# Attention over a conditioned sequence: one step numbering, side units in pieces, and more transposes through the DMA

## The chip, the cores and the metric

The kernel runs on one core of a Trainium2 chip. The metric is the time of one execution on the device, in microseconds, and the figure for a kernel is the median of its runs. Granted clock is the share of TensorE's 2.4 GHz that the chip allows; 0.5 is its other level, 1.2 GHz.

## The reference

Causal attention with one shared key and value head, 16 query heads, a batch of 2, 2048 positions, 512 features and head size 64, between two layer norms, added to its input:

```python
xn = layernorm(x, g_in)
q = (xn @ Wq).reshape(b, n, H, DH).transpose(0, 2, 1, 3) * DH ** -0.5
k, v = (xn @ Wkv)[..., :DH], (xn @ Wkv)[..., DH:]     # one null key and value in front of each
sim = einsum('bhid,bjd->bhij', q, k) + bias           # bias: (16, 2048, 2048) f32
attn = softmax(where(causal & mask, sim, -big))
out = einsum('bhij,bjd->bhid', attn, v)
return x + layernorm(out.reshape(b, n, H * DH) @ Wo, g_out)
```

## The kernel before, in words

The 2048 queries are cut into 16 **tiles** of 128 (t = 0 to 15). Tile t attends to its t + 1 blocks of 128 keys. A tile has 32 **rows**, one for each head and batch entry; row r belongs to head r // 2 and batch entry r % 2. A row's keys go in **groups** of up to four blocks, G of them: one in tiles 0 to 3, two in 4 to 7, three in 8 to 11, four in 12 to 15. One group of one row is a **step**.

For every row the work goes through these stations:

- TensorE: scores of 512 keys, two f16 products into one of two slots of `sp` (L682, L684), each of which waits for the bias addition two before it (`biased`).
- VectorE: adds the bias from `bs`, keeps the running minimum of the negated scores and writes the row into `ps` (L1152; four row slots). The bias of a head is loaded by SyncE (`load_bias`, L384) and its diagonal block is masked by GpSimd first (`edge`, L477). VectorE waits for the load at the first addition of a head and for the edge at the last addition of its first row.
- ScalarE: the exponential of a row (L831); in tiles from `TURN_FROM` on a small operation before it makes the shift (L828, `lifted`), and no scale 16384 is needed later.
- TensorE transposes P in f32, four blocks into one slot of `tp` (L696); ScalarE writes its f16 high half (L781, `p_high`), VectorE the low half (L941, `p_low`); TensorE then multiplies by V with three f16 products per block (L721, L723, L725).
- In tiles 8 to 15 (`TURN_FROM = 8`) keys 0 to 511 of every row go another way: GpSimd makes both halves in `hl` (`split`, L554 and L555, 128x512 each), SyncE issues one DMA transpose into `pt` (`turn_row`, L400), and this group is multiplied last in its row.

**Side units** run beside the steps: for the next tile x (two transposed units), q (eight units of 12 products), k (12), v (24); for the tile before att (four transposed units) and out (four of 24 products). All are `other(...)`: TensorE fills a slot of `tp` (L617, L628, L660), ScalarE takes the high half, VectorE the low half or the statistics. They share the numbering `unit_of` and the four slots with the P groups, and a unit is computed in one go at the end of a step.

Each engine runs its own unrolled list. TensorE in a step s transposes P of step s + 3 (`AHEAD`), computes a score product some 3 rows ahead (`scored`), and multiplies step s by V. VectorE in step s adds a bias, then makes the low half of step s + 3. Tiles are separate loops: the last three steps of a tile transpose nothing (`here`), `first()` issues three transposes at the start of the next, and `look_ahead` takes the first scores of the next tile.

The order of the other queues matters for the change:

- GpSimd, row r of tile t: first the edges of all heads h with 2h <= 32t + r + `edge_lead` (heads counted over all tiles; the lead is 10 in tiles 0 to 3, 6 in tiles 4 to 7, 4 after), then the split of row r + 2 if it is one of the DMA's, then at r % 8 == 2 the denominators of the last eight rows (L507, L516), at r % 8 == 5 the null key's shifts (L490) and the normalisation (L529, L533), at r = 3 the final rows of tile t - 2.
- SyncE, head h of tile t: all waiting transposes up to row 2h - 5, then the bias load of head h; at h = 7 also the store of tile t - 2, the residual of tile t - 1 and x of tile t + 2. The load waits for the additions of the head that held its slot: four heads back in tiles 0 to 7, two after.

Of the kernel before, what the change touches and what calls it, by code (L numbers as in the profile page):

```python
# [24 lines left out]
P = 128  # L25
# [3 lines left out]
EXP = 2 * CHUNK  # L29
AHEAD = 3  # L30
SCORES_AHEAD = 2
TP = 4
BODY = 8
TURN_FROM = 8
# [10 lines left out]
def cond_attention(nc, x, bias, cond, mask, g_in, null_bias, wq, wkv, wo, g_out, out):  # L45
# [11 lines left out]
    with ExitStack() as ctx:  # L57
# [75 lines left out]
        sp = ctx.enter_context(nc.psum_tensor("sp", [P, 2, CHUNK], F32))  # L133
# [31 lines left out]
        unit_free = sem("unit_free")  # L165
        scores_full = sem("scores_full")
# [29 lines left out]
        def blocks(t):  # L196
            return t + 1

        def groups(t):

            return [range(g, min(g + GROUP, t + 1)) for g in range(0, t + 1, GROUP)]

        def chunk(t, ck, width=CHUNK):

            return ck * width, min((ck + 1) * width, (t + 1) * P)

# [4 lines left out]
        def exps(t):  # L211

            return 1 if turned(t) else -(-(t + 1) * P // EXP)

        def lead(t):

            return 2 if len(groups(t)) == 1 or turned(t) else 1

        def scored(t):

            G = len(groups(t))
            return 3 * G + 1 if turned(t) else min(2 * G + SCORES_AHEAD, 3 * G + 1)

        def group_here(t, at):

            return (at + 1) % len(groups(t)) if turned(t) else at
# [5 lines left out]
        def on_pe(t, at):  # L232

            return not (turned(t) and group_here(t, at) == 0)

        def bias_slots(t):
            return 4 if 4 * (t + 1) * P <= 2 * N else 2

        def edge_lead(t):

            return {1: 10, 2: 6}.get(len(groups(t)), 4)
# [5 lines left out]

# [6 lines left out]
        COST = {"x": 4, "q": 12, "k": 12, "v": 10, "att": 4, "out": 24}  # L254
# [5 lines left out]


        number = {(0, *u): n for n, u in enumerate(PROLOGUE)}
        unit_of, pe_group, pe_step, turned_row, turned_step = {}, {}, [], {}, []
        beside, group_at, exp_at, bias_at = {}, {}, {}, {}
        u, ngroup, nexp = len(PROLOGUE), 0, 0
        uses = [0] * 4
        for t in range(QT):
            G = len(groups(t))
            beside[t] = []
            group_at[t], exp_at[t], bias_at[t] = ngroup, nexp, list(uses)  # L270
# [4 lines left out]
            start_at = 0 if t + 1 < QT else 3 * BODY * G // 2  # L275
            end_at, total, before = STEPS * G - AHEAD - scored(t) - 1, sum(COST[e[1]] for e in theirs), 0
            for e in theirs:
                beside[t].append((start_at + before * (end_at - start_at) // total, e))
                before += COST[e[1]]
            for f in range(-AHEAD, STEPS * G):  # L280
                if f + AHEAD < STEPS * G:
                    if on_pe(t, (f + AHEAD) % G):
                        unit_of[t, f + AHEAD] = u
                        pe_group[t, f + AHEAD] = len(pe_step)
                        pe_step.append(ngroup + f + AHEAD)
                        u += 1
                    else:
                        turned_row[t, (f + AHEAD) // G] = len(turned_step)
                        turned_step.append(ngroup + f + AHEAD)
                for at, e in beside[t]:  # L290
                    if at == f:
                        number[e] = u
                        u += 1
            ngroup += STEPS * G
            nexp += STEPS * exps(t)
            for k in range(bias_slots(t)):
                uses[k] += H // bias_slots(t)
        for n, e in enumerate(EPILOGUE):
            number[(QT - 1, *e)] = u + n

        def units_beside(t, it, f):

            x = BODY * len(groups(t)) * it + f
            return [e for at, e in beside[t] if at == x]


        def locate(t, it, f):

            G = len(groups(t))
            it, f = it + f // (BODY * G), f % (BODY * G)  # L310
            return it, f, f // G, f % G

        def here(it, f, t):

            return locate(t, it, f)[0] < TURNS

        def step_of(t, it, f):

            return BODY * len(groups(t)) * it + f

        def slot_of(t, it, f):

            return unit_of[t, step_of(t, it, f)] % TP

        def half_of(t, it, f):

            return pe_group[t, step_of(t, it, f)] % 4

        def group_of(t, it, f):
            return group_at[t] + BODY * len(groups(t)) * it + f  # L330

        def tile_loop(eng, t, first, turn):

            first()
            if t == 0:

                turn(0)
            for it in range(int(t == 0), TURNS):
                turn(it)

        def look_ahead(t, it, take, take_next):


            G = len(groups(t))
            ahead = AHEAD + scored(t)

            def at(f):
# [899 lines left out]
```

## Time and profile before

| | us |
|---|---|
| median of 3 runs | 2021.9 (2020.02 to 2026.28) |
| the profiled execution | 2029.59 |
| its span, first to last instruction | 2027.8 |
| mean granted clock | 0.979 |
| TensorE busy | 1769.5 (87%) |
| VectorE busy | 1651.8 (81%) |
| ScalarE busy | 1391.6 (69%) |
| GpSimd busy | 891.0 (44%) |
| bytes moved by the DMA | 251.97 MB, mean 124 GB/s |

Busy time is the time in which an engine had at least one instruction under way. A product on TensorE overlaps the next one, so the mean duration in a row is longer than what the product adds to the list; the distance between two starts shows what it holds. "a <- b" in a row of waits: the engine named first sat idle until the second one released it. In a stage row each engine's busy us stands with its count of instructions.

### The profile page before, as it was taken

The page shows a single profiled execution, that of the slowest core. Times are in us where ns is not written, and L with a number is a line of the kernel's source. Part 1 is how long each engine was busy: PE and PEld are TensorE (multiplying, and loading weights), DVE is VectorE, ACT ScalarE, POOL GpSimd, SP SyncE. Part 2 cuts the span into 40 slices and gives each one's busy share as a digit, 9 for nine tenths or more (in the row PEclk, how much of TensorE's full clock was granted, in tenths as well). Part 3 has the DMA queues.
Part 4 walks back from the last instruction along what each step waited for, and adds up shares of the span by engine and source line. Part 5 has one row for each costly group of instructions (what it writes and reads, how often), then busy time and mean ns, then how long its engine had stood idle before and what let it go on. Part 6 is the DMA issues. An engine that isn't in the chain of part 4 may idle for free.

```text
span 2027.8 us, 60418 instructions
## 1 busy us (share of the span) xinstructions
PE 1769.5 (87%) x22976; PEld 1408.6 (69%) x22976; DVE 1651.8 (81%) x4353; ACT 1391.6 (69%) x3085; POOL 891.0 (44%) x1264
## 2 busy tenths in 40 slices
PE   0688998889999988889898989899899989999996
PEld 0567787777787866667676667677677767776775
DVE  6787888788888878878887887888888888888884
ACT  1476777676767767776776776676676677767773
POOL 4054333232313146666564654545444454445443
PEclk9899999999999999999999999999999999999998
DMA  3123233232323238668797796667568556666662
GB/s 119 34 74 87 72 98 96 68 100 81 99 86 109 71 99 185 152 154 173 150 167 149 151 158 152 143 162 135 137 131 171 140 127 162 141 155 144 160 131 48
DMA packets 324736, 251.97 MB, mean 124 GB/s; under 512 B 276193, under 2 KB 282849, under 8 KB 321378
## 3 DMA queue, kind: packets, MB, share of 16 engines
q1 hardware_dynamic: 322448, 239.39, 50.5%
q10 hardware_dynamic: 2002, 8.73, 2.5%
q8 instruction: 184, 3.01, 0.6%
q14 instruction: 102, 0.84, 0.1%
HBM read 164.18 MB, written 8.39 MB: 85 GB/s over the span
## 4 chain that ended last, share of the span: by engine, by line
PE 50%; DVE 21%; issue 14%; ACT 10%; DMA 3%; POOL 1%; DVEq 1%; ACTq 0%; POOLq 0%
PE tp L617 17%; DVE ps L1152 12%; PE tp L696 10%; PE sp L682 7%; PE sp L684 6%; ACT pth L781 4%; PE op L721 3%; PE op L725 3%; PE op L723 3%; ACT ps L831 3%; DVE ptl L941 3%; DMA pt<-hl 2%; ACT qa L781 1%; DVE qa L941 1%; PE tp L660 1%
## 5 line engine op out<-in xcount | busy, mean ns | idle before, releaser
L781 ACT ACTIVATE pth<-tp 128x512 f16<-128x512 f32 (+3 forms) x1024 | 512.5, 512 | 228.4 <-PE tp L696 224.0
L941 DVE SCALAR_TENSOR_TENSOR ptl<-tp,pth 128x512 f16<-128x512 f32 (+3 forms) x1024 | 600.6, 587 | 64.3 <-ACT pth L781 61.8
L696 PE MATMUL tp<-ident,ps 128*128 128x128 f32 x3328 | 562.8, 283 | 20.4 <-ACT ps L831 18.8
L682 PE MATMUL sp<-k,qa 128*128 128x512 f16 (+3 forms) x1280 | 451.5, 353 | 117.4 <-DVE rowmin L1152 109.8
L1152 DVE CUSTOM_DVE_ANT_0 ps<-sp,bs,rowmin 128x512 f32<-128x512 f32 (+3 forms) x768 | 494.9, 644 | 62.3 <-DVE rowmin L1152 36.3
L684 PE MATMUL sp<-k,qb 65*128 65x512 f16 (+3 forms) x1280 | 451.7, 353 | 0.0
L831 ACT ACTIVATE ps<-ps,lifted 128x1152 f32<-128x1152 f32 (+7 forms) x256 | 417.4, 1630 | 8.3
L721 PE MATMUL op<-v,pth 128*128 128x64 f16 x3328 | 401.6, 194 | 9.5 <-DVE ptl L941 9.3
L725 PE MATMUL op<-v,ptl 128*128 128x64 f16 x3328 | 399.1, 193 | 0.0
L723 PE MATMUL op<-v,pth 128*128 128x64 f16 x3328 | 398.4, 193 | 0.0
L696 PEld LDWEIGHTS tp<-ident,ps 128*128 128x128 f32 x3328 | 369.8, 143 | 36.2 <-issue 15.6
L554 POOL CAST hl<-ps 128x512 f16<-128x512 f32 x256 | 156.5, 611 | 528.6 <-ACT ps L831 511.0
L721 PEld LDWEIGHTS op<-v,pth 128*128 128x128 f16 x3328 | 313.1, 99 | 105.0 <-DVE ptl L941 12.6
L1152 DVE CUSTOM_DVE_ANT_0 ps<-sp,bs,nsn 128x512 f32<-128x512 f32 (+3 forms) x512 | 354.9, 694 | 17.9 <-PE sp L684 5.7
L723 PEld LDWEIGHTS op<-v,pth 128*128 128x128 f16 x3328 | 303.9, 98 | 94.0 <-issue 2.7
L555 POOL TENSOR_TENSOR hl<-ps,hl 128x512 f16<-128x512 f32 x256 | 296.9, 1160 | 21.1
L725 PEld LDWEIGHTS op<-v,ptl 128*128 128x128 f16 x3328 | 300.9, 98 | 0.0
L682 PEld LDWEIGHTS sp<-k,qa 128*128 128x128 f16 x1280 | 126.8, 99 | 176.6 <-DVE rowmin L1152 157.0
L831 ACT ACTIVATE ps<-ps,rowmin 128x128 f32<-128x128 f32 (+7 forms) x256 | 197.8, 773 | 6.0 <-DVE rowmin L1152 5.9
L617 PE MATMUL tp<-xth,wqh 128*128 128x256 f16 x512 | 144.1, 281 | 46.3 <-DVE wql L941 21.0
L941 DVE SCALAR_TENSOR_TENSOR qa<-tp,qa 64x256 f16<-64x256 f32 x256 | 108.3, 423 | 80.5 <-ACT qa L781 77.2
L781 ACT ACTIVATE qa<-tp 64x256 f16<-64x256 f32 x256 | 96.9, 378 | 111.8 <-PE tp L617 109.4
(129 smaller groups left out, 3194.0 us busy)
## 6 DMA issues: line engine op xcount, KB each, us to landing
bs<-in_fside_16xSxS SPq DMA_DIRECT2D x16, 1024.0 KB, 5.4
bs<-in_fside_16xSxS SPq DMA_DIRECT2D x16, 960.0 KB, 5.4
bs<-in_fside_16xSxS SPq DMA_DIRECT2D x16, 896.0 KB, 5.0
bs<-in_fside_16xSxS SPq DMA_DIRECT2D x16, 832.0 KB, 4.9
bs<-in_fside_16xSxS SPq DMA_DIRECT2D x16, 768.0 KB, 4.9
bs<-in_fside_16xSxS SPq DMA_DIRECT2D x16, 704.0 KB, 5.2
bs<-in_fside_16xSxS SPq DMA_DIRECT2D x16, 640.0 KB, 4.5
bs<-in_fside_16xSxS SPq DMA_DIRECT2D x16, 576.0 KB, 4.3
```

The lines of the kernel that those rows point to most:

```text
L555: nc.gpsimd.tensor_tensor(low, p, high, ALU.subtract).then_inc(split_ready, 1)
L617: ins = nc.tensor.matmul(dst, a, m, start=i == 0, stop=i == len(pairs) - 1, skip_group_check=True)
L682: nc.tensor.matmul(dst, qa[:, t % 2, h, j % 2, :], k1[:, j % 2, a:e], start=True, stop=False, skip_group_check=True)
L684: nc.tensor.matmul(dst, qb[0:DH + 1, t % 2, h, j % 2, :], k2[0:DH + 1, j % 2, a:e], start=False, stop=True, skip_group_check=True).then_in ...
L696: ins = nc.tensor.transpose(tp[:, slot_of(t, it, f), i * P:(i + 1) * P], ps[:, j % ROWS, kb * P:(kb + 1) * P], ident[:, :])
L721: nc.tensor.matmul(dst, ph[:, a], v[:, kb, j % 2, 0, :], start=at == 0 and i == 0, stop=False, skip_group_check=True)
L723: nc.tensor.matmul(dst, ph[:, a], v[:, kb, j % 2, 1, :], start=False, stop=False, skip_group_check=True)
L725: ins = nc.tensor.matmul(dst, pl[:, a], v[:, kb, j % 2, 0, :], start=False, stop=last and kb == groups(t)[g][-1], skip_group_check=True)
L781: return nc.scalar.activation(dst, src, ACT.Copy, scale=scale)
L831: nc.scalar.activation(ps[:, j % ROWS, a:e], ps[:, j % ROWS, a:e], ACT.Exp, bias=most, scale=-1.0, accum_out=rsum[:, t % 2, c, j % 2, span ...
L941: return nc.vector.scalar_tensor_tensor(out=dst, in0=src, scalar=scale, in1=hi_half, op0=ALU.mult, op1=ALU.subtract)
L1152: nc.vector.tensor_tensor_reduce(ps[:, j % ROWS, a:e], sp[:, f % 2, 0:e - a], bias_row(t, j // 2, a, e), -1.0, least, ALU.add, ALU.min, ro ...
```

## The change

- One numbering of steps runs over all tiles. `steps` is the list of (row, group), with rows counted to 512; `turn_p`, `times_v`, `p_high`, `p_low`, `exp` and `scores` go by it, and `first`, `turn`, `look_ahead`, `here` are gone. Which scores are computed in a step is in `pieces_at`: up to 3.25 rows ahead of step s + 3 (4 rows in tiles 0 to 3).
- From tile 4 on (`APART_FROM`) side units have the slot 3 of `tp` for themselves, with semaphores `side_full`, `side_high`, `side_free`; P groups rotate over slots 0 to 2. A side unit's products are spread over the steps up to one step before the next unit's (`beside` holds (unit, lo, hi)), and a unit's first piece waits for the low half of the unit before (`side_free`). ScalarE and VectorE take it after the last piece.
- VectorE makes the low half of step s + 2 (`LOW_AHEAD`) from tile 4 on, not s + 3.
- `TURN_FROM` is 4. In tiles 4 to 7 the rows of batch entry 1 send keys 0 to 511 through GpSimd and the DMA (64 more rows, 256 fewer f32 transposes); all rows of these tiles use the lifted shift.
- The exponential of a row is issued when its first step is no further than s + 3 + `exp_ahead` (2, 3, 5, 6 steps for one to four groups).
- `edge_lead`, the order on GpSimd and the order on SyncE keep their rules, with `turned_row` now holding the new rows.

```diff
-SCORES_AHEAD = 2
+LOW_AHEAD = 2
-TURN_FROM = 8
+TURN_FROM = 4
+EVERY_FROM = 8
+APART_FROM = 4
+APART = TP - 1
...
+        def goes_by_dma(row):
+            t = row // STEPS
+            return turned(t) and (t >= EVERY_FROM or row % B == 1)
+        def products_of(row):
+            t, first = row // STEPS, GROUP if goes_by_dma(row) else 0
+            by_pe = [range(g, min(g + GROUP, t + 1)) for g in range(first, t + 1, GROUP)]
+            return by_pe + ([range(0, GROUP)] if goes_by_dma(row) else [])
...
         def edge_lead(t):
-            return {1: 10, 2: 6}.get(len(groups(t)), 4)
+            return 10 if t < 4 else 6 if t < 8 else 4
+        def exp_ahead(t):
+            return {1: 2, 2: 3, 3: 5, 4: 6}[per_row(t)]
+        def scores_ahead(t):
+            return 4.0 if per_row(t) == 1 else 3.25
...
+                apart.add(e)
+                number[e] = sides
+                sides += 1
+                room = max(1, start_at + before * (end_at - start_at) // total - at - 1)
+                for k in range(room):
+                    if k * cost // room < (k + 1) * cost // room:
+                        beside[at + k].append((e, k * cost // room, (k + 1) * cost // room))
...
 # SyncE
-                    while waiting and STEPS * waiting[0][0] + waiting[0][1] <= STEPS * t + 2 * h - 5:
+                    while waiting and waiting[0] <= STEPS * t + 2 * h - 5:
                         turn_row(waiting[1])
                         waiting = next(rows, None)
                     load_bias(t, h // 4, h % 4)
...
 # GpSimd, after the edges of this row
-                    ahead = divmod(STEPS * t + r + 2, STEPS)
-                    if ahead in turned_row:
-                        split(*ahead)
+                    if STEPS * t + r + 2 in turned_row:
+                        split(STEPS * t + r + 2)
...
 # TensorE
+                if lo == 0:
+                    if (t, kind, i) not in apart:
+                        unit(n)
+                    elif n == 0:
+                        eng.wait_ge(unit_free, apart_unit)
+                    else:
+                        eng.wait_ge(side_free, n)
...
+            for step in range(BEGIN, len(steps)):
+                if step + AHEAD in pe_group:
+                    turn_p(step + AHEAD)
+                for q in pieces_at[step]:
+                    if pieces[q][0] % STEPS == 0 and pieces[q][1] == 0:
+                        queries_ready(tile_of(pieces[q][0]))
+                    scores(q)
+                if step >= 0:
+                    times_v(step)
+                for (t, kind, i), lo, hi in beside[step]:
+                    other(t, kind, i, lo, hi)
```

## Rows read from the trace of the kernel before

**Rows 1.** The page, part 1: busy time of each engine.

```profile
PE 1769.5 (87%) x22976; PEld 1408.6 (69%) x22976; DVE 1651.8 (81%) x4353; ACT 1391.6 (69%) x3085; POOL 891.0 (44%) x1264
```

**Rows 2.** Timeline of ScalarE (start, duration): first exponentials of tiles 4 and 8.

```profile
314.35 0.83 ACT L831 ACTIVATE ps<-ps,rowmin 128x640 f32<-128x640 f32 x1 [0.38 <-DVE rowmin L1152]
...
732.05 1.26 ACT L831 ACTIVATE ps<-ps,lifted 128x1152 f32<-128x1152 f32 x1
```

**Rows 3.** Stages: length, busy PE, PEld, DVE, ACT, POOL, clock, DMA share, GB/s.

```profile
314.30:408.40 94.10, 81.30 (x1045) 67.95 (x1042) 76.93 (x240) 64.86 (x178) 28.35 (x50) 1.00 0.27 84
...
613.10:732.10 119.00, 111.07 (x1436) 90.33 (x1434) 102.14 (x244) 86.88 (x181) 26.95 (x48) 0.99 0.26 82
732.10:857.40 125.30, 107.08 (x1432) 84.06 (x1428) 99.00 (x295) 87.25 (x207) 79.49 (x107) 0.99 0.73 159
...
314.30:732.10 417.80, 381.27 (x4884) 315.56 (x4881) 354.81 (x954) 301.49 (x709) 109.80 (x193) 1.00 0.28 87
```

**Rows 4.** Waits, 732 to 1994 us: us in total, times, longest.

```profile
PE sp L682 <- DVE rowmin L1152: 88.3, 163, 2.2
...
DVE ptl L941 <- ACT pth L781: 52.3, 93, 2.3
...
DVE yhalf L1116 <- ACT y L781: 44.4, 32, 2.8
DVE qa L941 <- ACT qa L781: 41.9, 48, 3.0
...
PE op L721 <- DMA pt<-hl: 10.8, 2, 6.6
...
PE tp L617 <- DVE atl L941: 6.9, 8, 1.3
```

**Rows 5.** Stretches: a turn; the sum of seven turns; of seven inside.

```profile
1461.00:1475.00 14.00, 9.76 (x112) 7.48 (x109) 10.23 (x26) 8.62 (x19) 5.04 (x8) 0.88 0.53 143
...
sum 98.00, PE 71.14 PEld 52.76 DVE 73.91 ACT 61.22 POOL 46.91; mean PE 10.16 PEld 7.54 DVE 10.56 ACT 8.75 POOL 6.70
...
sum 98.00, PE 91.53 PEld 71.49 DVE 83.77 ACT 72.84 POOL 49.15; mean PE 13.08 PEld 10.21 DVE 11.97 ACT 10.41 POOL 7.02
```

**Rows 6.** Timeline of TensorE in tile 6: a transposed group and what follows.

```profile
564.71 0.63 PE L696 MATMUL tp<-ident,ps 128*128 128x128 f32 x4
565.17 0.38 PE L682 MATMUL sp<-k,qa 128*128 128x512 f16 x1
```

**Rows 7.** Groups by form, whole span: busy, mean ns, idle before.

```profile
L941 DVE SCALAR_TENSOR_TENSOR ptl<-tp,pth 128x512 f16<-128x512 f32 x640 | 439.4, 687 | 56.9 <-ACT pth L781 55.3
```

**Rows 8.** Timeline of GpSimd in tiles 7 and 8: edges, a split, a denominator's product.

```profile
648.24 0.29 POOL L477 TENSOR_SCALAR_AFFINE_SELECT bs<-bs 128x128 f32<-128x128 f32 x1 [5.31 <-DMA bs<-in_fside_16xSxS]
...
804.28 0.29 POOL L477 TENSOR_SCALAR_AFFINE_SELECT bs<-bs 128x128 f32<-128x128 f32 x1 [0.84 <-DMA bs<-in_fside_16xSxS]
804.78 0.61 POOL L554 CAST hl<-ps 128x512 f16<-128x512 f32 x1 [0.21 <-ACT ps L831]
805.48 1.16 POOL L555 TENSOR_TENSOR hl<-ps,hl 128x512 f16<-128x512 f32 x1
...
816.14 1.04 POOL L516 TENSOR_TENSOR nullv<-pn,nv 128x512 f32<-128x512 f32 x1
```

**Rows 9.** Timeline of SyncE's queue in tiles 7 and 8.

```profile
644.32 0.34 SPq L384 DMA_DIRECT2D bs<-in_fside_16xSxS  x1
...
798.12 0.42 SPq L384 DMA_DIRECT2D bs<-in_fside_16xSxS  x1
...
806.66 1.24 SPq L400 DMA_TRANSPOSE pt<-hl  x1
```

**Rows 10.** DMA issues, us to landing: tile 4, tile 7, one load behind a transfer (803.4:805.3).

```profile
bs<-in_fside_16xSxS SPq DMA_DIRECT2D x12, 320.0 KB, 3.3
...
bs<-in_fside_16xSxS SPq DMA_DIRECT2D x12, 512.0 KB, 3.8
...
bs<-in_fside_16xSxS SPq DMA_DIRECT2D x1, 576.0 KB, 4.4
```

More of the change, by code:

```diff
@@ new lines, in cond_attention, with tile_of, keys, on_pe @@
+        first_step.append(len(steps))
+        def tile_of(row):
+            return row // STEPS
+        def keys(step):
+            row, at = steps[step]
+            return products_of(row)[at]
+        def on_pe(step):
+            row, at = steps[step]
+            return not (goes_by_dma(row) and at == per_row(tile_of(row)) - 1)
+        pe_group, pe_step, turned_row, turned_step = {}, [], {}, []
+        for step, (row, at) in enumerate(steps):
+            if on_pe(step):
+                pe_group[step] = len(pe_step)
+                pe_step.append(step)
+            else:
+                turned_row[row] = len(turned_step)
+                turned_step.append(step)
@@ new lines, in cond_attention @@
+        BEGIN = -AHEAD - 1
+        pieces_at = {step: [] for step in range(BEGIN, len(steps))}
+        piece = 0
+        for step in range(BEGIN, len(steps)):
+            row, at = steps[min(max(step + AHEAD, 0), len(steps) - 1)]
+            done = row + (at + 1) / per_row(tile_of(row)) if step > BEGIN else 0
+            while piece < len(pieces):
+                theirs = pieces[piece][0]
+                part = (pieces[piece][1] // CHUNK + 1) / len(row_adds[theirs])
+                if theirs >= int(done) + ROWS or theirs + part > done + scores_ahead(tile_of(row)):
+                    break
+                pieces_at[step].append(piece)
+                piece += 1
@@ L251, in cond_attention @@
+        assert piece == len(pieces)
         BESIDE = [("x", 0), ("x", 1)] + [("q", i) for i in range(8)] + [
@@ L262, in cond_attention @@
         number = {(0, *u): n for n, u in enumerate(PROLOGUE)}
[L263 to L266, printed above, removed]
+        apart = set()
+        unit_of, beside = {}, {step: [] for step in range(BEGIN, len(steps))}
+        units, sides = len(PROLOGUE), 0
         for t in range(QT):
-            G = len(groups(t))
-            beside[t] = []
-            group_at[t], exp_at[t], bias_at[t] = ngroup, nexp, list(uses)
             theirs = ([(t + 1, *e) for e in PROLOGUE] if t + 1 < QT else []) + (
@@ L280, in cond_attention @@
[L280 to L293, printed above, removed]
@@ new lines, in cond_attention @@
+                for k in range(room):
+                    if k * cost // room < (k + 1) * cost // room:
+                        beside[at + k].append((e, k * cost // room, (k + 1) * cost // room))
+        for step in range(-AHEAD, len(steps)):
+            if step + AHEAD in pe_group:
+                if step + AHEAD >= first_step[STEPS * APART_FROM] and APART_FROM not in unit_of:
+                    unit_of[APART_FROM] = units
+                unit_of["p", step + AHEAD] = units
+                units += 1
+            for e, lo, hi in beside[step]:
+                if e not in apart:
+                    number[e] = units
+                    units += 1
@@ L307, in locate @@
[L307 to L330, printed above, removed]
@@ L1177, in _ @@
             norm_x(1)
-            for t in range(QT):
-                G = len(groups(t))
-                if t == 0:
-                    for n in range(scored(0)):
-                        add_bias(0, 0, n)
-                def first():
-                    for f in range(AHEAD):
-                        p_low(t, 0, f)
-                        add_bias(t, 0, scored(t) + f)
-                    if t > 1:
+            next_low = 0
+            for step in range(BEGIN, len(steps)):
+                for q in pieces_at[step]:
+                    add_bias(pieces[q][3])
+                row, at = steps[max(step, 0)]
+                while next_low < len(steps) and next_low <= step + (
+                        AHEAD if tile_of(row) < APART_FROM else LOW_AHEAD):
+                    if on_pe(next_low):
+                        p_low(next_low)
+                    next_low += 1
+                if step < 0:
+                    continue
+                t, r = tile_of(row), row % STEPS
+                if at == 0:
+                    if r == 0 and t > 1:
@@ L1215, in _ @@
-                tile_loop(eng, t, first, turn)
+                    if t == 0 and r < 2 * BODY and r % 2 == 1:
+                        if r < BODY:
+                            wo_maxes(r // 2)
+                        else:
+                            wo_low(r % BODY // 2)
+                for e, lo, hi in beside[step]:
+                    if hi == COST[e[1]]:
+                        other(*e)
             norm_y(QT - 2)
```

496 lines of the change are left out of this document (226 added, 270 removed).

## Prediction, made before the changed kernel was run

> **What bounds the kernel now.** The page's first part comes first: TensorE is busy for 87% of the span and VectorE for 81%, so two engines are near their limit and each waits for the other [rows 1]. An average over tiles hides the rest, so the span is cut next at the first exponential of each tile [rows 2] and read stage by stage [rows 3]. Tiles 4 to 7, which the change touches most, take 732.1 - 314.3 = 417.8 us; TensorE is busy for 81.3 of 94.1 us in tile 4 and 111.07 of 119.0 us in tile 7, GpSimd for only 28.35 and 26.95 us. In tile 8, where every row sends keys 0 to 511 through the DMA, GpSimd is busy for 79.49 us and the DMA engines for 73%, and the tile takes 125.3 us with less TensorE work than tile 7. The third view is that of the waits in tiles 8 to 15: the long wait of TensorE is for the bias additions that free the two score slots (88.3 us), those of VectorE are for ScalarE's high halves (52.3, 44.4 and 41.9 us) [rows 4]. The fourth is that of stretches of 14 us, seven at a tile turn and seven inside tiles: TensorE is busy for 71.14 of 98 us against 91.53, and in the row of a turn the granted clock is 0.88 [rows 5].
>
> **What leaves TensorE in tiles 4 to 7.** 64 rows lose four transposes each. Four begin at 564.71 and the score product behind them at 565.17, so they hold TensorE for 0.46 us (the 0.63 us of the row holds the tail of the last) [rows 6]: 64 x 0.46 = 29 us. VectorE loses 64 low halves of 0.687 us, 44 us [rows 7]; ScalarE loses 64 high halves and gains 128 small lifts. TensorE, the busiest, would set the gain: up to 29 us if nothing else came last.
>
> **What comes last instead: a closed loop through four queues.** I followed every queue that the new work is put on. GpSimd takes rows in order; in row R it first masks the diagonal (edge) of head H when 2H <= R + 6 in tiles 4 to 7, so in R = 2H - 6, and before that, in R = 2H - 7, it splits row 2H - 5. SyncE issues the transfer of row 2H - 5 just ahead of the bias load of head H ("<= STEPS * t + 2 * h - 5"), and waits for that split. So: split of 2H - 5, its transfer's issue, load of H, landing, edge of H on GpSimd, and only then the split of 2H - 3, which the next load waits for. In tiles 8 to 15 the lead is 4, two more splits stand between a load and its edge, and the loop is open. The load of head H has waited until now only for the additions of head H - 4. Who waits: VectorE for the bias and the edge, TensorE for VectorE and for the transposed tile.
>
> The price P of one turn of the loop, two rows:
> - split: 804.78 to 805.48 + 1.16 = 806.64, so 1.86 us [rows 8];
> - the transfer is issued at 806.66 and holds SyncE for 1.24 us, together 1.26 us [rows 9];
> - load issued to edge begun, 512 KB, nothing before it in the queue: 644.32 to 648.24, 3.92 us; 320 KB lands 0.5 us sooner (3.3 against 3.8), so 3.4 us in tile 4 [rows 10];
> - edge 0.29 us [rows 8, 10], and I allow 0.1 us for the two hand-overs that no row shows.
>
> That is 6.9 us in tile 4 and 7.4 us in tile 7, with 7.0 and 7.2 us between for 384 and 448 KB. A load behind a transfer can be later: one of 576 KB in tile 8 took from 798.12 to 804.28, 6.16 us to its edge, where 4.1 would follow from 3.92 us and the size [rows 8, 9], while a load issued right behind a transfer landed after 4.4 us, about as others of its size [rows 10]. The delay lies between 0 and 2 us; I take 0.3, near the second sample, as in the loop no other transfer is in flight. P is then 7.2, 7.3, 7.5 and 7.7 us; against it stand 94.1 / 16 = 5.9 us per head in tile 4 and 119.0 / 16 = 7.4 in tile 7, before the transposes are taken away [rows 3]. The loop is the slowest everywhere. Tile 4: the loop starts at its fourth head, 3 x 5.9 + 13 x 7.2 = 111; tile 5: 16 x 7.3 = 117; tile 6: 120; tile 7: 123; sum 471 us. Every fourth head the denominators stand between an edge and a split, 1.04 us and a small addition, 1.2 us [rows 8]: 16 x 1.2 = 19. The normalisation stands beside a load and costs nothing while the load takes longer than its 2.5 us (two operations of about the size of the 1.04 us one of [rows 8], and a wait); without that cover it would be 40 us. The store and the two loads of x at head 7 go ahead of one transfer and load per tile; no row shows such a meeting in these tiles, I put 3 us on each (0 to 6), 12. In all 502 us instead of 417.8: **+84 us**. Bounds: no delay behind a transfer, half of the denominators and no store, 463 us (+45); 1.7 us more in each of 61 turns, 104 us on top, +188.
>
> In this loop the setup of the load overlaps nothing. The Trainium skill, DMA: Bandwidth & Descriptors, section Rules for kernel authors, says to issue a DMA early, compute, and wait for its semaphore late; this speaks against the place of the load here. The same page gives about 2 us of fixed cost and about 358 GB/s from HBM: 320 KB would be 2.9 us, an estimate by that page, and the four tiles some 30 us shorter; [rows 10] have 3.3 us to landing, and that decides.
>
> **One numbering across tiles.** Before, no P transposes are issued in a tile's last three steps and three stand together at the start of the next, with no P.V between. The new loop has no turn. Per turn TensorE is short of (91.53 - 71.14) / 7 = 2.9 us, and a clock of 0.88 for 14 us costs another 1.7 us [rows 5]: 4.6 x 7 turns from tile 8 on = 32. I count 31, and 3 us for the short turns of tiles 1 to 3: **-34 us**. Bounds: 0, if a wait for the new tile's bias stays there, and -45. What is late next is TensorE's own work, so no more than this comes back.
>
> **The low half one step later (LOW_AHEAD 2).** The high half has a step more to be ready, so the 52.3 us that VectorE waits for it in tiles 8 to 15 [rows 4] can go. As VectorE and TensorE alternate as the last one, I count half: **-26 us** (0 to -52). Three slots in place of four cost nothing by count: three of four steps (two of three, with three groups) use a slot, so a transpose group still waits for one at least four steps back. In tiles 4 to 7 the same holds, three of four steps.
>
> **Side units in pieces, in one slot.** The last piece is two to four products instead of 12 or 24, so the waits of VectorE for the high halves of q and of the output (41.9 and 44.4 us [rows 4]) shrink by perhaps half, 43 us, of which half counts. Against it, the next unit waits until both halves of the one before are taken, two steps or, behind a transposed unit, one. No row shows that wait with one slot; the nearest is TensorE's wait for a side unit's low half, 6.9 us in 8 waits, 0.86 us each [rows 4]. With 20 units in each of tiles 8 to 14, and eight behind, 148 x 0.86 = 127 us at most, and 0 at least. At one unit in six waiting so, 21 us, both sides cancel: **0** (-43 to +84).
>
> **Exponentials later.** They are issued one or two steps nearer their use from tile 8 on, and so are split and transfer. TensorE waited for a transfer twice, 10.8 us [rows 4]; two steps on each such wait is **+4 us** (0 to +20).
>
> **Sum.** 84 - 34 - 26 + 0 + 4 = +28 us. The profiled execution took 2029.6 us, the span 2027.8 and 1.8 around it, so 2057.6; it stands 7.7 us above the median of the three runs, and on the median the forecast is 2021.9 + 28 = 2050.
>
> **Rivals.**
> - *Deeper gains in tiles 8 to 15.* If most of VectorE's waits go, 110 us and not 56, the result is 1994 or thereabouts. For it: three waits of VectorE in [rows 4] add up to 138.6 us. Against it: VectorE itself is then at its limit. Chance 0.17.
> - *The loop doesn't bind (the other sign).* Place: GpSimd's edge of head H. If a load lands before GpSimd comes to the edge, P falls to what the engines need; this decides as soon as P is under 5.9 us in tile 4. Then tiles 4 to 7 give 29 us of transposes and 12 of turns, the rest -57: 2021.9 - 98 = 1924. Against it: the four parts of P without any delay are 6.9 us. 0.11.
> - *One slot for side units.* TensorE stands at the first piece of half of them: +63, 2113. It decides where an exponential gets between the last piece and the high half. 0.14.
> - *TensorE's clock.* With 2 us idle in each head of tiles 4 to 7 the clock falls for good: 352 us of work (381.27 busy [rows 3] less 29) would take 704, +286 us less what the loop already costs: near 2250. It takes more than half of the stretch at the lower level to outlast the loop. The turns of [rows 5] show the fall behind short idle stretches. 0.03. The Trainium skill, TensorE: Matmul & The Clock Gate, Part 1, has the same direction, an idle engine falls to half rate.
> - *They cancel*, or the rotation changes nothing where it counts: within 0.3%. 0.09.
> - The forecast: 0.46.
>
> About 0.3%, 6 us, is what a measurement of this kernel can tell from no change. Slower is the forecast, the slot and the clock, 0.63; the same 0.09; faster the first two, 0.28. The forecast's own range is 2000 to 2100; to leave out no more than 2 in 10 it goes from 1975, below the first rival, to 2125, above the third.
>
> **What would show it.** In tiles 4 to 7: a length of about 500 us; GpSimd's edge waiting for the bias load in nearly every head, 3 to 4 us each; in SyncE's rows a load right behind each transfer, 7.2 to 9 us from load to load; VectorE idle before the bias addition; TensorE busy for 70 to 80%. In tiles 8 to 15: no fall of clock at the turns, VectorE's wait for the high half near zero, and whether TensorE waits for a side unit's low half. The forecast is wrong if the loads in tiles 4 to 7 stand well ahead of their edges, or if tiles 8 to 15 shorten by more than 80 us.

## The result and the profile after

The changed kernel takes 2105.97 us (median of 4 runs, 2098.41 to 2114.32) against 2020.96 us for the kernel before; the ratio is 1.0411, 95% interval 1.0369 to 1.0452. The profiled execution has a span of 2107.0 us, 79.2 more than before.

Since the change moves the exponentials, stages are cut here at the first P.V product of each tile on TensorE. The first fence has them for the kernel before, the second for the changed one (tiles 4 to 7, 8 to 11, 12 to 15, and the end). Columns: length, busy PE, PEld, DVE, ACT, POOL, clock, DMA share, GB/s.

```profile
320.90:739.20 418.30, 380.73 (x4859) 314.60 (x4857) 354.49 (x949) 303.05 (x710) 112.09 (x194) 1.00 0.29 88
739.20:1297.30 558.10, 496.45 (x6647) 388.72 (x6646) 450.19 (x1206) 394.37 (x833) 328.82 (x434) 0.98 0.77 158
1297.30:1993.60 696.30, 640.07 (x8762) 497.59 (x8760) 588.05 (x1513) 495.68 (x926) 322.14 (x421) 0.99 0.65 143
1993.60:2027.80 34.20, 17.45 (x119) 13.51 (x115) 9.54 (x19) 4.37 (x10) 9.03 (x11) 0.75 0.13 46
```

```profile
319.30:845.50 526.20, 401.29 (x4603) 305.65 (x4601) 321.87 (x882) 306.18 (x764) 215.08 (x306) 0.89 0.44 103
845.50:1399.90 554.40, 495.13 (x6650) 385.61 (x6650) 450.67 (x1205) 397.80 (x834) 329.86 (x436) 0.97 0.73 159
1399.90:2066.00 666.10, 630.91 (x8761) 480.18 (x8761) 587.72 (x1517) 509.33 (x931) 322.83 (x423) 1.00 0.63 150
2066.00:2107.00 41.00, 19.58 (x118) 13.87 (x114) 9.90 (x19) 4.37 (x10) 9.53 (x11) 0.73 0.12 39
```

Tiles 4 to 7 take 108 us more, tiles 8 to 15 34 us less (4 and 30), the end 7 us more, and what lies ahead 2 us less. TensorE, 91% busy in tiles 4 to 7 before, is busy for 76% of them, at a granted clock of 0.89, although 256 transposes are gone.

Who waits there: the waits of the changed kernel from 319.3 to 845.5 us (us in total, times, longest).

```profile
POOL bs L497 <- DMA bs<-in_fside_16xSxS: 286.3, 58, 7.4
...
DVE ps L1143 <- DMA bs<-in_fside_16xSxS: 111.2, 44, 5.7
...
PE op L751 <- DMA pt<-hl: 41.1, 32, 4.5
...
PE sp L715 <- DVE rowmin L1143: 38.4, 36, 5.3
```

Almost every edge (58 of 64) waits for its bias load, 4.9 us each, and VectorE waits for bias loads 44 times. The loop itself can be read off two timelines of tile 5: SyncE's queue and GpSimd.

```profile
506.60 1.23 SPq L420 DMA_TRANSPOSE pt<-hl  x1
507.87 0.58 SPq L404 DMA_DIRECT2D bs<-in_fside_16xSxS  x1
514.27 1.23 SPq L420 DMA_TRANSPOSE pt<-hl  x1
515.55 0.58 SPq L404 DMA_DIRECT2D bs<-in_fside_16xSxS  x1
521.52 1.23 SPq L420 DMA_TRANSPOSE pt<-hl  x1
```

```profile
505.41 1.16 POOL L573 TENSOR_TENSOR hl<-ps,hl 128x512 f16<-128x512 f32 x1
506.52 0.21 POOL L509 TENSOR_TENSOR pn<-lifted,nsn 128x8 f32<-128x8 f32 x1
506.69 1.27 POOL L547 TENSOR_TENSOR att<-att,nullv 128x512 f32<-128x512 f32 x1
508.17 1.04 POOL L551 TENSOR_TENSOR att<-att,den 128x512 f32<-128x512 f32 x1 [0.20 <-POOL att L547]
512.14 0.29 POOL L497 TENSOR_SCALAR_AFFINE_SELECT bs<-bs 128x128 f32<-128x128 f32 x1 [2.94 <-DMA bs<-in_fside_16xSxS]
512.38 0.61 POOL L572 CAST hl<-ps 128x512 f16<-128x512 f32 x1
513.08 1.16 POOL L573 TENSOR_TENSOR hl<-ps,hl 128x512 f16<-128x512 f32 x1
519.39 0.29 POOL L497 TENSOR_SCALAR_AFFINE_SELECT bs<-bs 128x128 f32<-128x128 f32 x1 [5.15 <-DMA bs<-in_fside_16xSxS]
```

The split ends at 506.57, the transfer goes out at 506.60, the load at 507.87; the edge starts at 512.14, the next split at 512.38, it ends at 514.24, the next transfer goes out at 514.27. These are turns of 7.67 and 7.25 us. In the first one GpSimd makes the null key's shifts and the normalisation while the load is under way, and then waits 2.94 us for it; in the second it does nothing but wait, 5.15 us, for the load that it has released itself.

These two turns are among the short ones. The first split of the loop ends where the stage begins, at 319.20 us, and the split that closes its turn 61 ends at 820.90:

```profile
318.04 1.16 POOL L573 TENSOR_TENSOR hl<-ps,hl 128x512 f16<-128x512 f32 x1
...
819.74 1.16 POOL L573 TENSOR_TENSOR hl<-ps,hl 128x512 f16<-128x512 f32 x1
```

So the mean turn takes 501.7 / 61 = 8.22 us, with the denominators, the store and the loads of x in it. A bias load of 448 KB lands later than it did, in tile 6 before and after (us to landing):

```profile
bs<-in_fside_16xSxS SPq DMA_DIRECT2D x12, 448.0 KB, 3.5
...
bs<-in_fside_16xSxS SPq DMA_DIRECT2D x13, 448.0 KB, 4.3
```

From tile 8 on the long waits of VectorE of [rows 4] have changed. The waits of VectorE and of TensorE in the changed kernel, 845.5 to 2066 us:

```profile
DVE ps L1143 <- PE sp L717: 70.7, 125, 1.8
DVE qa L930 <- ACT qa L795: 27.5, 40, 1.6
...
DVE yhalf L1105 <- ACT y L795: 9.3, 18, 1.2
...
DVE ptl L930 <- ACT pth L795: 3.3, 3, 2.0
```

```profile
PE tp L639 <- DVE atl L930: 25.4, 19, 2.1
PE sp L715 <- DVE rowmin L1143: 19.6, 44, 1.4
PE tp L639 <- DVE qa L930: 15.2, 21, 1.3
PE tp L658 <- DVE xtl L930: 13.1, 7, 2.4
```

The same rows of the kernel before, from 732 to 1994 us, that [rows 4] leaves out:

```profile
DVE ps L1152 <- PE sp L684: 20.6, 26, 7.6
...
PE tp L617 <- DVE xtl L941: 5.2, 5, 1.5
```

VectorE's wait for the high half of P is 3.3 us after 52.3, that for the output's high half 9.3 after 44.4, and TensorE's for free score slots 19.6 after 88.3. In their place VectorE waits for scores, 70.7 us after 20.6. TensorE waits at the first piece of side units, until VectorE has made the low half of the unit before (`atl`, `qa`, `xtl`): 54 us in these three rows, against 12.1 us in its two rows before (6.9 in [rows 4], and 5.2).

### The profile page after: what moved, and what is told of

Its sections match the earlier page's. It is cut to its first block, busy times and chain, and to the rows that moved or that the text cites. A ratio compares the mean times of both kernels' runs of the same rounds, so it can differ in the third digit from the quotient of the medians.

```text
span 2107.0 us, 60066 instructions
## 1 busy us (share of the span) xinstructions
PE 1780.1 (84%) x22720; PEld 1380.6 (66%) x22720; DVE 1620.0 (77%) x4289; ACT 1411.8 (67%) x3149; POOL 996.5 (47%) x1376
## 4 chain that ended last, share of the span: by engine, by line
PE 50%; DVE 13%; DMA 12%; issue 8%; ACT 6%; POOL 4%; SPq 1%; DVEq 0%; POOLq 0%; ACTq 0%
PE tp L639 13%; PE tp L727 11%; DMA bs<-in_fside_16xSxS 9%; PE sp L715 7%; PE sp L717 7%; DVE ps L1143 6%; PE op L751 4%; PE op L755 3%; PE op L753 3%; DMA pt<-hl 2%; ACT ps L841 2%; POOL hl L573 2%; DVE ptl L930 2%; ACT pth L795 1%; DVE qa L930 1%
## 5 line engine op out<-in xcount | busy, mean ns | idle before, releaser
L930 DVE SCALAR_TENSOR_TENSOR ptl<-tp,pth 128x512 f16<-128x512 f32 (+3 forms) x960 | 554.8, 578 | 5.8 <-ACT pth L795 5.5
L841 ACT ACTIVATE ps<-ps,lifted 128x640 f32<-128x640 f32 (+11 forms) x384 | 543.9, 1416 | 12.4
L727 PE MATMUL tp<-ident,ps 128*128 128x128 f32 x3072 | 522.5, 284 | 7.4 <-ACT ps L841 5.4
L1143 DVE CUSTOM_DVE_ANT_0 ps<-sp,bs,nsn 128x512 f32<-128x512 f32 (+3 forms) x512 | 355.5, 695 | 182.5 <-DMA bs<-in_fside_16xSxS 111.2
L572 POOL CAST hl<-ps 128x512 f16<-128x512 f32 x320 | 195.9, 612 | 528.4 <-ACT ps L841 520.1
L751 PEld LDWEIGHTS op<-v,pth 128*128 128x128 f16 x3072 | 290.4, 100 | 156.2 <-DVE ptl L930 81.8
L573 POOL TENSOR_TENSOR hl<-ps,hl 128x512 f16<-128x512 f32 x320 | 371.5, 1161 | 26.4
L751 PE MATMUL op<-v,pth 128*128 128x64 f16 x3072 | 381.9, 196 | 1.4 <-DVE ptl L930 1.1
L753 PE MATMUL op<-v,pth 128*128 128x64 f16 x3072 | 377.4, 195 | 0.0
L753 PEld LDWEIGHTS op<-v,pth 128*128 128x128 f16 x3072 | 285.9, 100 | 77.5 <-issue 8.5
L497 POOL TENSOR_SCALAR_AFFINE_SELECT bs<-bs 128x128 f32<-128x128 f32 x256 | 77.5, 304 | 384.0 <-DMA bs<-in_fside_16xSxS 377.4
L751 PE MATMUL op<-v,pt 128*128 128x64 f16 x1280 | 148.3, 194 | 50.0 <-DMA pt<-hl 49.9
L639 PE MATMUL tp<-woh,ath 128*128 128x256 f16 x512 | 144.4, 282 | 42.4 <-DVE atl L930 41.0
```

What stands on the lines that cost most here:

```text
L573: nc.gpsimd.tensor_tensor(low, p, high, ALU.subtract).then_inc(split_ready, 1)
L639: ins = nc.tensor.matmul(dst, a, m, start=i == 0, stop=i == len(pairs) - 1, skip_group_check=True)
L727: ins = nc.tensor.transpose(tp[:, unit_slot(n), i * P:(i + 1) * P], ps[:, row % ROWS, kb * P:(kb + 1) * P], ident[:, :])
L751: nc.tensor.matmul(dst, ph[:, a], v[:, kb, b, 0, :], start=at == 0 and i == 0, stop=False, skip_group_check=True)
L753: nc.tensor.matmul(dst, ph[:, a], v[:, kb, b, 1, :], start=False, stop=False, skip_group_check=True)
L841: nc.scalar.activation(ps[:, row % ROWS, 0:(t + 1) * P], ps[:, row % ROWS, 0:(t + 1) * P], ACT.Exp, bias=most, scale=-1.0, accum_out=rsum[ ...
```

## The experiments

Stage lengths are those of the profiled executions, cut as above; a median and its ratio to the kernel before, measured on the same chip, stand beside them. A stage length comes from a single execution. Kernels with the same code from tile 8 on show how well it repeats: tiles 12 to 15 take 666.1 to 666.6 us in the first four changed kernels of the table, tiles 8 to 11 take 552.0 to 560.3; f3_low3_shared and g2_numbering differ by 1.4 and by 12.0 us. A difference of less than 12 us in tiles 8 to 11 therefore shows nothing by itself.

| kernel | median us | ratio (95%) | tiles 4-7 | tiles 8-11 | tiles 12-15 | end |
|---|---|---|---|---|---|---|
| before | 2020.96 | | 418.3 | 558.1 | 696.3 | 34.2 |
| the change | 2105.97 | 1.0411 (1.0369-1.0452) | 526.2 | 554.4 | 666.1 | 41.0 |
| e1_lead4_from5 | 2025.55 | 0.9999 (0.9977-1.0021) | 441.5 | 560.3 | 666.3 | 41.1 |
| e2_load_first | 1993.34 | 0.9845 (0.982-0.987) | 409.1 | 559.4 | 666.4 | 41.7 |
| e3_turn8 | 2007.72 | 0.9916 (0.989-0.9942) | 423.6 | 552.0 | 666.6 | 41.2 |
| e5_whole | 2120.11 | 1.0458 (1.0408-1.0508) | 504.4 | 575.0 | 677.2 | 41.4 |
| f1_low3 | 1975.41 | 0.9755 (0.972-0.979) | 398.0 | 555.8 | 662.8 | 41.8 |
| f2_low3_whole | 2009.38 | 0.9927 (0.9897-0.9956) | 405.2 | 568.6 | 668.4 | 39.4 |
| f3_low3_shared | 1968.59 | 0.972 (0.9679-0.9761) | 390.2 | 557.2 | 665.1 | 36.9 |
| f4_exp_early | 1996.95 | 0.9864 (0.9823-0.9905) | 405.0 | 551.4 | 676.0 | 41.0 |
| g2_numbering | 1987.37 | 0.9814 (0.979-0.9838) | 398.7 | 569.2 | 666.5 | 35.3 |
| h1_low3_early | 1994.28 | 0.9852 (0.9832-0.9873) | 401.8 | 558.6 | 672.5 | 40.2 |
| g1_spaced | 1917.56 | 0.9465 (0.944-0.9491) | 377.7 | 518.1 | 667.0 | 35.9 |
| g3_all_rows | 1943.87 | 0.96 (0.9575-0.9625) | 404.3 | 514.6 | 667.8 | 36.5 |

### The loop, cut in two places

**e1_lead4_from5**: the edge two rows later.

```diff
-            return 10 if t < 4 else 6 if t < 8 else 4
+            return 10 if t < 4 else 6 if t < 5 else 4
```

> The changed kernel with GpSimd's edge of a head two rows later (lead 4 in place of 6) in tiles 5 to 7; tile 4 keeps its lead and is the control. Loop theory (split, transfer, bias load, edge, next split follow one another, 8.1 to 8.4 us per head): two splits then stand between a load and its edge, the loop opens, and tiles 5 to 7 fall from 399.8 us to about 300, tile 4 stays at 126; the whole near 2006. Rival (the transfers' own cost, DMA traffic, or the single slot of the side units holds these tiles): the lead changes nothing, tiles 5 to 7 stay within 15 us of 400, the whole near 2105.

Tiles 5 to 7 fell from 399.8 to 323.7 us (98.6, 105.2, 119.9), tile 4 from 126.5 to 117.8; the whole is 2025.55 us, not 2006. The rival falls. The gain is three quarters of what was expected. TensorE still waits 27 us at side units in tiles 5 to 7; that this is what is missing was not shown. Tile 4 is no strict control, since its last rows already meet edges of the next tile. In these tiles only every second row is split, so one split, and not the two of the expectation, comes between a load and its edge: the circle is not gone, but spans two heads instead of one.

**e2_load_first**: the load ahead of the transfer.

```diff
-                    while waiting and waiting[0] <= STEPS * t + 2 * h - 5:
+                    while waiting and waiting[0] <= STEPS * t + 2 * h - (7 if t < EVERY_FROM else 5):
```

> The changed kernel with the other side of the loop cut: in tiles 4 to 7 SyncE issues the bias load of head h before the transfer of row 2h - 5, not after it (limit 2h - 7). Loop theory: a load no longer waits for the split that stands just ahead of its edge, so all four tiles fall, from 526 us to about 400, the whole to about 1980, and GpSimd's wait for bias loads (about 75 us per tile) nearly goes. Rival (GpSimd's work or the transfer itself is the price): tiles 4 to 7 stay above 500 us.

All four tiles fell, to 409.1 us. The waits of this kernel in tiles 4 to 7 (314.1 to 723.3 us):

```profile
POOL hl L572 <- ACT ps L841: 149.2, 55, 8.9
...
POOL bs L497 <- DMA bs<-in_fside_16xSxS: 30.3, 22, 6.0
...
DVE ps L1143 <- DMA bs<-in_fside_16xSxS: 4.1, 1, 4.1
PE op L751 <- DMA pt<-hl: 3.7, 3, 2.6
```

286.3 us of waits at the edge became 30.3, 111.2 of VectorE became 4.1, 41.1 of TensorE 3.7. What GpSimd waits for now is the exponential that it splits (149.2 us), and no longer its own load. The work is the same, with as many transfers and as many bytes; only the order of two instructions on SyncE differs. So the closed loop cost 117 us, and not the DMA transposes. Here too the circle spans two heads: load H stands behind the split of row 2H - 7, and edge H ahead of that of row 2H - 3.

**e3_turn8**: no new transfers.

```diff
-TURN_FROM = 4
+TURN_FROM = 8
```

> The changed kernel without its new transfers (the DMA is used from tile 8 on, as before the change): one numbering, side units in pieces and their slot alone. If the new transfers cause the loss, tiles 4 to 7 come to 395 to 415 us (418 before, 526 with the transfers), tiles 8 to 15 stay at 1220, the whole near 1985, which is below 2021. Rival (the side units' single slot costs in tiles 4 to 7 too): 430 us and more there, the whole above 2010.

Tiles 4 to 7 take 423.6 us: 103 less than with the transfers, though 5 above the kernel before. The forecast held for the transfers and missed for the rest (395 to 415). Part of the miss is a wait that neither the changed kernel nor e2_load_first has: without the transfers every group goes through the three slots, and TensorE waits at a slot of P until VectorE, one step later than before, has made the low half (320.2 to 743.7 us):

```profile
PE tp L727 <- DVE ptl L930: 14.7, 35, 1.6
```

Against e2_load_first the transfers give 14.5 us in tiles 4 to 7, half of the 29 us that leave TensorE, and this wait goes with them. The whole is 2007.72, above the expected 1985.

### Side units: pieces, slot and distance

**e5_whole**: side units at once, in their own slot.

```diff
-                room = max(1, start_at + before * (end_at - start_at) // total - at - 1)
+                room = 1
```

> The changed kernel with each side unit computed in one go again, in its own slot. Tiles 8 to 15 are read (1220 us), as tiles 4 to 7 are held by the loop. If the pieces are what shortened them, VectorE again waits for the high halves behind long bursts and they take 20 to 40 us more. Rival (the one slot costs more than the pieces gain): the slot is then free earlier before the next unit, TensorE's waits for side low halves (about 70 us in tiles 8 to 15) shrink, and they take 10 to 40 us less.

Tiles 8 to 15 take 1252.2 us, 32 more, 11 of them in tiles 12 to 15, where stages repeat best: the pieces are worth something like that. Tiles 4 to 7 were 22 us shorter; why is open.

**f1_low3, f2_low3_whole, f3_low3_shared** build on e2_load_first. f1 sets `LOW_AHEAD = 3`, f2 adds `room = 1`, f3 puts the side units back among the four slots:

```diff
-APART_FROM = 4
+APART_FROM = 16
...
-        apart_unit = unit_of[APART_FROM]
...
-            apart.add((QT - 1, *e))
-            number[(QT - 1, *e)] = sides
-            sides += 1
+            number[(QT - 1, *e)] = units
+            units += 1
+        apart_unit = units
```

> Base of this group is the kernel of e2_load_first (1993.34 us; tiles 8 to 15 take 1226 us), where the loop is open. Here the low half is made for step s + 3 again (LOW_AHEAD 3). If the later low half is worth what was forecast, VectorE waits for ScalarE's high half again (52 us before the change, 4 after) and tiles 8 to 15 take 10 to 26 us more. Rival (that wait only hid others): within 5 us of 1226.

> As f1_low3, and each side unit in one go, still in its own slot. A step to the next kernel: against f1_low3 it shows the pieces alone; as in e5_whole 20 to 35 us more in tiles 8 to 15 (1252 us there against 1220).

> As f2_low3_whole, but side units and P groups share the four slots again, as before the change: what is left of the change is the numbering, the later exponentials and the new transfers. Against f2_low3_whole it shows the single slot alone. If that slot costs TensorE its waits for side low halves, tiles 8 to 15 are 30 to 50 us shorter than in f2_low3_whole, and the end of the kernel returns from 41 to 34 us. Rival (the slot is harmless, its waits only replace others): within 10 us.

f1 is faster than e2_load_first, 1975.41 against 1993.34 (the intervals of the two ratios don't meet): the expectation had the wrong sign. f2 is 34 us slower than f1 and 41 us slower than f3 by the medians (2009.38, 1975.41 and 1968.59). Pieces are worth the first, a slot shared with the P groups the second. The stage lengths show less of it, as the profiled execution of f2 is the fastest of its nine (2001.03 us): in tiles 8 to 15 f2 takes 18.4 us more than f1 (20 to 35 expected) and 14.7 more than f3 (30 to 50 expected), in tiles 4 to 7 15.0 more than f3. The end came back to 36.9, not 34. Against each other f1 and f3 differ by 7 us in the median, with intervals that overlap: pieces with a slot of their own are worth about what they cost.

**g1_spaced**: more distance behind transposed units, and the last tile's units over four slots.

```diff
-            total, before = sum(COST[e[1]] for e in theirs), 0
+            total, before = sum(max(COST[e[1]], 10 if t >= APART_FROM else 0) for e in theirs), 0
...
-                before += cost
+                before += max(cost, 10 if t >= APART_FROM else 0)
...
+            if t == QT - 1 and kind in ("att", "out"):
+                return (APART + EPILOGUE.index((kind, i))) % TP
...
+                    elif t == QT - 1 and kind in ("att", "out"):
+                        eng.wait_ge(side_free, max(n - APART, number[QT - 1, *EPILOGUE[0]]))
```

> The kernel of f1_low3 with the transposed side units (x, att) given as much distance to the next unit as ten products, not four, and the last tile's att and out units rotating over all four slots. Most of TensorE's side waits are behind transposed units (29 us for att, 9 for x in tiles 8 to 15). If the short distance is their cause, tiles 4 to 15 are 15 to 30 us shorter than in f1_low3 and the end returns from 42 to 36 us: near 1950. Rival (the wait follows the single slot wherever it is): no more than the 6 us of the end.

1917.56 us, 58 less than f1_low3 and 5% less than the kernel before: twice what was expected. 20 us came in tiles 4 to 7, 38 in tiles 8 to 11, 6 at the end, none in tiles 12 to 15 (4 longer), where a transposed unit already had two steps in most places. The edit gives it two steps instead of one in tiles 4 to 7, and three instead of one or two in tiles 8 to 11. The spacing and the slots of the last tile's units were changed in one run; the end is the only stage that the second part touches. TensorE's waits in tiles 8 to 11, of f1_low3 and of g1_spaced:

```profile
PE tp L639 <- DVE atl L930: 18.7, 14, 2.1
...
PE tp L658 <- DVE xtl L930: 7.3, 4, 2.4
```

```profile
PE tp L641 <- DVE atl L934: 4.7, 7, 0.9
...
PE tp L662 <- DVE xtl L934: 1.0, 3, 0.5
```

The same stage cut out as a whole, in the same order of kernels (columns as in the first table of stages):

```profile
716.30:1272.10 555.80, 494.80 (x6649) 390.44 (x6648) 449.33 (x1204) 397.85 (x834) 329.42 (x436) 0.97 0.71 158
```

```profile
695.20:1213.30 518.10, 480.93 (x6649) 379.84 (x6648) 448.15 (x1204) 399.48 (x834) 329.81 (x436) 1.00 0.77 170
```

These two waits fall by 20 us together. The granted clock rises from 0.97 to 1.00 and the same 6649 products keep TensorE busy for 13.9 us less. The size of the second part was what the expectation lacked.

**g3_all_rows**: every row of tiles 4 to 7 through the DMA (`EVERY_FROM = 4`, with the limit of SyncE kept at 2h - 7 in tiles 4 to 7).

> The kernel of g1_spaced with every row of tiles 4 to 7 going through the DMA, 64 rows more, 29 us of transposes less. With the loop open, every second row gave 15 us (423.6 to 409.1). If TensorE still sets the pace, tiles 4 to 7 lose another 5 to 15 us. Rival: two splits, two transfers and a load per head need about 2 x 1.9 us on GpSimd and 2 x 1.3 us on SyncE, and the transfers come too late for rows of 3 us: 10 us and more longer.

404.3 us in tiles 4 to 7 after 377.7: the rival holds, every second row is better than every row here. TensorE waits for the transfers (320.2 to 724.5 us; in g1_spaced it is 5.6 us in 3 waits):

```profile
PE op L755 <- DMA pt<-hl: 41.2, 23, 5.6
```

Which of GpSimd, SyncE or the landing makes them late was not separated.

### Numbering and exponentials

**g2_numbering**: f3_low3_shared with `TURN_FROM = 8`.

> The kernel of f3_low3_shared without the new transfers: before the change plus the one numbering and the later exponentials, nothing else. Forecast for the numbering alone was 31 us in tiles 8 to 15, 3 in tiles 1 to 3 and, where no loop stands, 12 in tiles 4 to 7. If right: tiles 4 to 7 near 405 us (418 before, 390 with transfers), tiles 8 to 15 near 1222 (1254 before), the whole near 1980. Rival (the gain there came with the transfers): the whole above 2005.

1987.37 us, 38 us below the kernel before by the ratio. By stages: 20 us in tiles 4 to 7, 19 in tiles 8 to 15 (32 in f3_low3_shared, whose tiles 8 and 9 are 11 us shorter than here with the same code), 4 in tiles 1 to 3. Where the exponentials keep their distance, in tiles 1 to 3, the 4 us are the numbering's (3 forecast). In tiles 4 to 7 (12 forecast) the new numbering issues them a step earlier, three steps ahead and not two, and a wait of TensorE of the kernel before (320.9 to 739.2 us) does not occur in g2_numbering:

```profile
PE tp L696 <- ACT ps L831: 14.7, 33, 0.8
```

So up to 15 of the 20 us may be the earlier exponential, and not the missing turn. In tiles 8 to 15 the numbering and the later exponentials came together (31 us forecast for the first); no run parts them there.

**f4_exp_early and h1_low3_early**: exponentials as early as before the change, on e2_load_first and on f1_low3.

```diff
-            return {1: 2, 2: 3, 3: 5, 4: 6}[per_row(t)]
+            return {1: 2, 2: 3, 3: 6, 4: 8}[per_row(t)]
```

> The kernel of e2_load_first with the exponentials issued one step earlier in tiles 8 to 11 and two steps earlier in tiles 12 to 15, as before the change. Forecast was 4 us for the later ones: tiles 8 to 15 shorter by 0 to 10 us, mostly TensorE's waits for transfers (about 30 us in these tiles). Rival (ScalarE then waits for the additions with the high halves behind it): 10 us and more longer.

> The kernel of f1_low3 (1975.41 us) with the exponentials issued early as before the change. In every kernel measured with either the later low half or the later exponentials VectorE's wait for the high half of P is about 3 us in tiles 8 to 15 (50 before the change). If the later exponentials alone cured it, it comes back here, to 20 us and more, and tiles 8 to 15 take 10 to 30 us more than 1219. Rival (the numbering cured it): it stays near 3 us and the time within 8 us.

As a whole, f4 makes no difference that can be told. It takes 8 us less in tiles 8 to 11, which shows nothing, and 10 more in tiles 12 to 15. h1 is slower than f1, 1994.28 against 1975.41, with 13 us more in tiles 8 to 15, 10 of them again in tiles 12 to 15, and the wait is back: two steps earlier cost the same 10 us with either low half. VectorE's waits from 850 to 1900 us in h1_low3_early:

```profile
DVE ptl L930 <- ACT pth L795: 36.8, 95, 0.8
```

In e2_load_first, f1_low3 and f4_exp_early this wait is near 3 us. So either the later exponential or the later low half removes it; with both, one is idle. The numbering does not: h1 has it, and the wait is there.

## Why the prediction was right and wrong

The direction, the place and the mechanism held: slower, in tiles 4 to 7, by a loop of split, transfer, load and edge. The time lies inside the range of 1975 to 2125, but 56 us above the 2050 of the forecast; in the two profiled spans +79.2 us stand against +28, so the size was off by nearly a factor of three. Two terms failed: the low half one step later has the wrong sign, and the delay of a load behind a transfer was taken too small. In tiles 8 to 15 errors of other terms went the other way (the exponentials, forecast +4, gave 10 us), and that hid part of it: luck. By the terms of the sum:

- **Tiles 4 to 7, +84 forecast, +108 measured.** The forecast's 13 turns of 7.2, 16 of 7.3, 16 of 7.5 and 16 of 7.7 us, with 19 + 12 us for denominators, store and loads of x, make a mean of 7.94 us; 8.22 were measured, 17 us more in 61 turns. The other 7 us are at the ends: the loop starts with the stage, not at its fourth head, and its last turn ends 24.6 us before the stage does. The mis-sized part is the delay of a load behind a transfer. 0.3 us was taken, with the reason that no other transfer is in flight in the loop. But the transfer just ahead is: it lands 3.1 us after its issue, and the load goes out 1.27 us after that issue. By the medians the loads of 320, 384, 448 and 512 KB land after 4.1, 4.0, 4.3 and 4.4 us, where they took 3.3, 3.3, 3.5 and 3.8 before, 0.6 to 0.8 us more. Part of the excess was given back: an edge and its hand-over to the next split take 0.24 us (512.14 to 512.38), and not 0.39. The Trainium skill, DMA: Bandwidth & Descriptors, section Rules for kernel authors, says to issue a DMA early and to wait for its semaphore late, so that its setup overlaps with compute. This case agrees: with the load issued ahead of the transfer (e2_load_first) tiles 4 to 7 take 117 us less.
- **One numbering, -34 forecast.** It was -34 without tiles 4 to 7, where the loop stands, and -46 with the 12 us there. g2_numbering gives -38 with tiles 4 to 7 among them, and has the later exponentials too. Near as a sum, but not shown as a cause: of the 20 us in tiles 4 to 7 up to 15 may come from exponentials a step earlier, which I had not counted, and in tiles 8 to 15, with the later ones, it is 19 (g2) to 32 us (f3). What the numbering gives by itself is open.
- **The low half one step later, -26 forecast: the step that failed.** It has the wrong sign. f1_low3 without it is 18 us faster, 11 in tiles 4 to 7 and 7 in tiles 8 to 15. I had given the later low half a wait that the later exponentials remove as well: in f1_low3 it is 3.6 us, not 52.3. And I had not looked for its price. In tiles 4 to 7 TensorE waits behind transposed side units (`atl` and `xtl`) for 27.8 us in e2_load_first and 19.9 in f1_low3, 8 of the 11 us; and in e3_turn8 it waits 14.7 us at the slots of P. My count of four steps spoke of which slot is reused, and not of when VectorE comes to it. What makes the 7 us in tiles 8 to 15 is open, as these waits are about as long there in both kernels.
- **Exponentials later, +4 forecast.** Wrong sign as well, where they move by two steps: tiles 12 to 15 are 10 us shorter with them (f4_exp_early, h1_low3_early). With the low half back they are worth 19 us as a whole (h1 against f1). With the later low half, as in the change, no difference of the whole can be told.
- **Side units, 0 forecast.** Near as a sum (f1 against f3, 7 us, with intervals that overlap), and both parts are real: by the medians the pieces give 34 us and the slot costs 41. But the wait was mis-sized: one unit in six at 0.86 us, 21 us, was forecast, and in tiles 8 to 15 of the changed kernel TensorE waits 56 times at 148 side units, 60.7 us. And g1_spaced shows that most of the slot's price came from the distance of one step behind a transposed unit, which I had named and not priced by itself. Part of it was clock: 0.97 against 1.00 in tiles 8 to 11, 13.9 us of TensorE's busy time for the same products.
- **The end, not in the sum, +7 measured.** The last tile's eight units stand in one slot with nothing beside them; over four slots (g1_spaced) 6 us come back.

The gap of 51 us is then 24 in tiles 4 to 7, 19 in tiles 8 to 15 (-53 forecast, -34 measured), 7 at the end and 1 ahead.

Of the rivals, "the loop doesn't bind" was wrong in this kernel and right in e2_load_first, at 1993 and not at 1924. "One slot for side units" is nearest by the number, 2113, but not by its place: tiles 8 to 15 did not get longer, and its waits were part of the truth. The clock in tiles 4 to 7 fell to 0.89 and not for good.

## What to carry to other kernels

Before an operation is moved to a DMA, walk the in-order queues that it is put on and ask whether a wait on one of them now closes a circle with a load that other work needs; the period of that circle times its count is the length of the stage, if it is longer than the work, and the cure can be an order of two instructions (117 us here). Where two edits cure the same wait, only one is worth having, and the other's price stays. A buffer of its own for slow side work wants distance between its users as well as finer pieces: the distance gave 58 us here, with 6 of the end among them, and the pieces 34.

## What was not expected of the hardware

- A bias load issued right behind a DMA transpose on the same queue landed 0.6 to 0.8 us later than in the kernel before (448 KB: 4.3 against 3.5 us by the medians of tile 6), though the one sample of before showed nearly no delay (576 KB: 4.4 us in tile 8).
- Waits of TensorE of at most 2.4 us each, 35 of them at side units in tiles 8 to 11 of f1_low3, 40 us in all, went with a granted clock of 0.97 over 556 us. In g1_spaced 24 such waits of at most 0.9 us, 16 us in all, were left; the clock was 1.00, and the same products were busy 14 us less.
